# Rebuilding the front of a four-part transformer kernel: load order, expert-weight split and the position stage

### What is the reference?

```python
def _L0_attn_ref(x, ln_g, ln_b, Wq, bq, Wk, bk, Wv, bv, Wp, Wo, bo, u_bias, v_bias):
    ...
    xn = (x - mu) / jnp.sqrt(var + 1e-05) * ln_g + ln_b
    q = (xn @ Wq + bq).reshape(B, S, H, dh)
    ...
    p = (pe @ Wp).reshape(S, H, dh)
    content = jnp.einsum('bihd,bjhd->bhij', q + u_bias, k)
    pos = jnp.einsum('bihd,jhd->bhij', q + v_bias, p)
    pos = _relative_shift(pos)
    attn = jax.nn.softmax((content + pos) * scale, axis=-1)
...
x = x + _L0_attn_ref(_layernorm(x, axis=-1), ...)
x = x + _L0_ffn_ref(_layernorm(x, axis=-1), ...)    # experts W1, W2: m_w1, m_w2 (and split halves)
x = x + _L1_attn_ref(_layernorm(x, axis=-1), ...)   # c_wq, c_wk, c_wv (and split halves)
x = x + _L1_ffn_ref(_layernorm(x, axis=-1), ...)
```

### What was edited?

The tokens, the position tables and 13 tensors of the first layer's attention are loaded first, and only they are waited for by the first matmuls. The three narrow weights are split behind the position projection; the other 22 constants are issued in the second block, ahead of the writes. ScalarE's high halves of the two expert weights move to portions 20 and 40 of the second block, VectorE's low half of the first to portion 40, and GpSimd's of the second into the second block too. The stacks are made at portions 0, 5, 10 and 15 and not all ahead of portion 0, in two pairs of PSUM banks. The first two heads are read back as soon as their own writes and those of the slot that they overwrite have landed, without the wait for all writes; that wait comes behind them. The full diff:

```diff
--- before.py
+++ after.py
@@ -108,6 +108,8 @@
 
 WRITTEN = {3: 14, 5: 15}
 SPLIT = ("c_wq", "c_wk", "c_wv", "m_w1", "m_w2")
+NARROW = SPLIT[0:3]
+FIRST = ("a_lng", "a_lnb", "ident", "sel_q", "sel_k", "a_bq", "a_u", "a_v", "a_bk", "a_wq", "a_wk", "a_wv", "a_bv")
 
 
 
@@ -153,6 +155,9 @@
     for _ in letters_:
         BANKS.append(ring_[len(BANKS) % 2])
 AHEAD = ("AD" * NU)[0:NU]
+STACKED = (0, 5, 10, 15)
+STACK_BANKS = ((2, 0), (5, 6))
+WIDE = (20, 40)
 AHEAD_BANKS = [(1, 3)[u_ % 2] for u_ in range(NU)]
 
 
@@ -225,6 +230,7 @@
         swapped = tuple(ctx.enter_context(nc.semaphore("c_swapped_%d" % u)) for u in range(2))
         x_loaded = ctx.enter_context(nc.semaphore("x_loaded"))
         out_stored = ctx.enter_context(nc.semaphore("out_stored"))
+        first_loaded = ctx.enter_context(nc.semaphore("first_loaded"))
         consts_loaded = ctx.enter_context(nc.semaphore("consts_loaded"))
         narrow_loaded = ctx.enter_context(nc.semaphore("narrow_loaded"))
         up_loaded = ctx.enter_context(nc.semaphore("up_loaded"))
@@ -401,21 +407,22 @@
             act.wait_ge(*after(b, "f_xt_pe", 0))
             act.activation(xt[:], bank(at), ACT.Identity, bias=k["a_lnb"][:], scale=k["a_lng"][:]).then_inc(sem["f_xt_act"], 1)
 
-        CONSTS = 16 * (len(held) + 2)
+        CONSTS = 16 * (len(held) - len(FIRST))
+        FIRSTS = 16 * (len(FIRST) + 2)
         rows_of = "o (a p) d -> p (o a) d"
 
         with nc.Block() as block:
             @block.sync
             def _(sp):
+                sp.dma_start(xin[:], ins["x"][0:1].rearrange(rows_of, p=P)).then_inc(x_loaded, 16)
+                sp.dma_start(wpc, ins["wp_cols"]).then_inc(first_loaded, 16)
+                sp.dma_start(pet, ins["pe_t"]).then_inc(first_loaded, 16)
+                for name in FIRST:
+                    sp.dma_start(held[name][:], ins[name]).then_inc(first_loaded, 16)
                 for name in staged:
                     sp.dma_start(staged[name], ins[name]).then_inc(loaded[name][0], 16)
-                for name, tile in held.items():
-                    sp.dma_start(tile[:], ins[name]).then_inc(consts_loaded, 16)
-                sp.dma_start(wpc, ins["wp_cols"]).then_inc(consts_loaded, 16)
-                sp.dma_start(pet, ins["pe_t"]).then_inc(consts_loaded, 16)
-                sp.dma_start(xin[:], ins["x"][0:1].rearrange(rows_of, p=P)).then_inc(x_loaded, 16)
-                sp.wait_ge(setup_pool, 2)
-                sp.wait_ge(setup_dve, len(SPLIT) - 1 + 5 + G)
+                sp.wait_ge(setup_pool, 3)
+                sp.wait_ge(setup_dve, 5 + G)
                 for q in range(HG):
                     sp.dma_start(pz[32 * q:32 * q + 32, q:AH_:HG, 1:S + 1], compact[32 * q:32 * q + 32, :, :]
                                  ).then_inc(positions_spread, 16)
@@ -423,56 +430,55 @@
             @block.gpsimd
             def _(pool):
                 pool.memset(half[:], -0.5).then_inc(setup_pool, 1)
+                pool.memset(qv[:, :, S:S + 4], 0.0).then_inc(setup_pool, 1)
+                pool.wait_ge(setup_pool, 2)
                 pool.memset(pz[:], 0.0).then_inc(setup_pool, 1)
-                pool.memset(qv[:], 0.0).then_inc(setup_pool, 1)
+                first_rstd(pool, 0, 0)
+                first_rstd(pool, 0, 1)
                 pool.memset(xo[:], 0.0).then_inc(setup_pool, 1)
-                pool.wait_ge(setup_dve, 2)
                 pool.memset(va[:], 0.0).then_inc(setup_pool, 1)
                 pool.wait_ge(setup_pool, 5)
                 pool.memset(va_rows[:, :, :, ADH:ADH + 1], 1.0).then_inc(setup_pool, 1)
-                pool.wait_ge(setup_act, len(SPLIT))
-                pool.tensor_tensor(split["m_w2"][:, 1, :], staged["m_w2"], split["m_w2"][:, 0, :], ALU.subtract).then_inc(setup_pool, 1)
-                first_rstd(pool, 0, 0)
-                first_rstd(pool, 0, 1)
-                pool.wait_ge(setup_pool, 7)
+                pool.wait_ge(setup_pool, 6)
 
             @block.scalar
             def _(act):
-                for name in staged:
-                    act.wait_ge(*loaded[name])
-                    act.activation(split[name][:, 0, :], staged[name], ACT.Copy).then_inc(setup_act, 1)
                 for g in range(G):
                     act.wait_ge(setup_pe, g + 1)
                     act.activation(phi[g], bank(1 + g), ACT.Copy).then_inc(setup_act, 1)
+                for name in NARROW:
+                    act.wait_ge(*loaded[name])
+                    act.activation(split[name][:, 0, :], staged[name], ACT.Copy).then_inc(setup_act, 1)
                 first_copy(act, 0, 0)
 
             @block.tensor
             def _(pe):
-                pe.wait_ge(consts_loaded, CONSTS)
+                pe.wait_ge(first_loaded, FIRSTS)
                 for g in range(G):
                     pe.matmul(bank(1 + g), wpc[:, g, :], pet, start=True, stop=True).then_inc(setup_pe, 1)
                 first_transpose(pe, 0, 0)
 
             @block.vector
             def _(dve):
-                for i, name in enumerate(list(staged)[:-1]):
-                    dve.wait_ge(setup_act, i + 1)
-                    dve.tensor_tensor(split[name][:, 1, :], staged[name], split[name][:, 0, :], ALU.subtract).then_inc(setup_dve, 1)
-                dve.wait_ge(consts_loaded, CONSTS)
                 dve.wait_ge(x_loaded, 16)
                 first_stats(dve, 0, xin, 0)
+                dve.wait_ge(first_loaded, FIRSTS)
                 dve.tensor_tensor(bqu[:], k["a_bq"][:], k["a_u"][:], ALU.add).then_inc(setup_dve, 1)
                 dve.tensor_tensor(bqv[:], k["a_bq"][:], k["a_v"][:], ALU.add).then_inc(setup_dve, 1)
                 dve.tensor_tensor(hk[:], k["a_bk"][:], k["sel_k"][:].to_broadcast([P, G]), ALU.mult).then_inc(setup_dve, 1)
-                dve.wait_ge(setup_dve, len(SPLIT) + 1)
+                dve.wait_ge(setup_dve, 2)
                 dve.tensor_tensor(hqu[:], bqu[:], k["sel_q"][:].to_broadcast([P, G]), ALU.mult).then_inc(setup_dve, 1)
                 dve.tensor_tensor(hqv[:], bqv[:], k["sel_q"][:].to_broadcast([P, G]), ALU.mult).then_inc(setup_dve, 1)
                 first_norm(dve, 0, xin, 0)
                 for g in range(G):
-                    dve.wait_ge(setup_act, len(SPLIT) + g + 1)
+                    if g == 2:
+                        first_norm(dve, 0, xn, 1)
+                    dve.wait_ge(setup_act, g + 1)
                     dve.scalar_tensor_tensor(out=compact[:, g, :], in0=phi[g], scalar=k["sel_k"][:], in1=bank(1 + g),
                                              op0=ALU.mult, op1=ALU.add).then_inc(setup_dve, 1)
-                first_norm(dve, 0, xn, 1)
+                for i, name in enumerate(NARROW):
+                    dve.wait_ge(setup_act, G + i + 1)
+                    dve.tensor_tensor(split[name][:, 1, :], staged[name], split[name][:, 0, :], ALU.subtract).then_inc(setup_dve, 1)
 
         nums = sorted(t.num for t in sem.values())
         nc.all_engine_barrier(sems_to_clear=range(nums[0], nums[-1] + 1))
@@ -577,41 +583,70 @@
         with nc.Block() as block:
             @block.sync
             def _(sp):
+                for name, tile in held.items():
+                    if name not in FIRST:
+                        sp.dma_start(tile[:], ins[name]).then_inc(consts_loaded, 16)
                 for h in range(AH_):
                     a_write(sp, 0, h, AHEAD)
-                a_read_ahead(sp, 0)
+                sp.wait_ge(written[0], 16)
+                sp.wait_ge(written[1], 16)
+                sp.wait_ge(written[3], 16 * SLOT.count(3))
+                a_read(sp, 0, sem["a_ahead"])
+                a_read(sp, 1, sem["a_ahead"])
+                for u in range(4):
+                    sp.wait_ge(written[u], 16 * SLOT.count(u))
+                sp.wait_ge(consts_loaded, CONSTS)
                 sp.wait_ge(sem["a_ahead"], 16 * 2)
+
+            @block.gpsimd
+            def _(pool):
+                pool.wait_ge(setup_act, G + len(SPLIT))
+                pool.tensor_tensor(split["m_w2"][:, 1, :], staged["m_w2"], split["m_w2"][:, 0, :], ALU.subtract).then_inc(setup_pool, 1)
+                pool.wait_ge(setup_pool, 7)
 
             @block.scalar
             def _(act):
-                for g in range(G):
-                    a_high(act, 0, g, 0, 2)
-                    a_high(act, 0, g, 1, 0)
                 for u in range(NU):
+                    if u in STACKED:
+                        g = STACKED.index(u)
+                        a_high(act, 0, g, 0, STACK_BANKS[g % 2][0])
+                        a_high(act, 0, g, 1, STACK_BANKS[g % 2][1])
+                    if u in WIDE:
+                        name = ("m_w1", "m_w2")[WIDE.index(u)]
+                        act.wait_ge(*loaded[name])
+                        act.activation(split[name][:, 0, :], staged[name], ACT.Copy).then_inc(setup_act, 1)
                     if AHEAD[u] == "A":
                         a_ext_act(act, 0, u, AHEAD, AHEAD_BANKS)
 
             @block.vector
```

(32 more changed lines are left out.)

### What did one profiled run look like?

One profiled execution on the slowest core, in us unless ns is written; L12 is line 12 of the kernel. 1 busy time (PEld: TensorE's weight loads), 2 busy tenths in 40 slices (PEclk: granted clock), 3 DMA queues, 4 the chain that ended last, 5 costly groups with the idle time before them and its releaser, 6 DMA issues.

```text
span 2569.0 us, 44770 instructions
## 1 busy us (share of the span) xinstructions
PE 2160.6 (84%) x15656; PEld 1294.9 (50%) x15656; DVE 1775.4 (69%) x4849; ACT 1743.8 (68%) x3533; POOL 730.0 (28%) x731
## 2 busy tenths in 40 slices
PE   3678879889888889889798898888888888987887
PEld 1235635456454555446455564545644464554644
DVE  3466676856967678766777668685697767864593
ACT  3366657866777667777577676786677766874764
POOL 3000254003720146003450036301371024600472
PEclk8589989999999999999998999999999999989998
DMA  4763332533243442433316323353414344151010
GB/s 164 327 218 154 142 133 95 188 144 153 98 145 128 185 175 72 168 148 144 148 59 217 160 119 123 113 169 164 164 72 168 134 170 160 67 191 39 16 56 5
DMA packets 121808, 352.92 MB, mean 137 GB/s; under 512 B 11112, under 2 KB 21488, under 8 KB 104944
## 3 DMA queue, kind: packets, MB, share of 16 engines
q1 hardware_dynamic: 121584, 350.06, 36.4%
HBM read 146.07 MB, written 169.87 MB: 123 GB/s over the span
## 4 chain that ended last, share of the span: by engine, by line
PE 49%; ACT 19%; DVE 15%; issue 9%; POOL 1%; DMA 1%; SPq 0%; DVEq 0%; ACTq 0%; POOLq 0%
PE ps L1411 6%; PE ps L1585 5%; PE ps L1496 4%; PE ps L1424 4%; PE ps L1498 4%; PE ps L1497 4%; PE ps L1533 3%; ACT v L821 3%; DVE ps L1057 3%; ACT pt L893 3%; PE ps L1571 2%; PE ps L482 2%; DVE pt L1169 2%; PE ps L1596 2%; DVE ext L1191 2%
## 5 line engine op out<-in xcount | busy, mean ns | idle before, releaser
L821 ACT ACTIVATE v<-ps,mx 128x512 f32<-128x512 f32 x416 | 277.4, 690 | 90.4 <-DVE mx L1057 89.0
L1411 PE MATMUL ps<-k_ident,v 128*128 128x128 f32 x1664 | 245.8, 294 | 40.4 <-ACT v L821 15.3
L893 ACT ACTIVATE pt<-pt,mn 128x128 f32<-128x128 f32 (+3 forms) x512 | 279.7, 551 | 0.0
L778 POOL TENSOR_TENSOR pt<-pt 128x512 f16<-128x512 f32 x128 | 149.9, 1173 | 439.8 <-ACT pt L974 439.8
L1411 PEld LDWEIGHTS ps<-k_ident,v 128*128 128x128 f32 x1664 | 194.9, 149 | 151.5 <-ACT v L821 56.6
L751 POOL TENSOR_SCALAR pt<-pt,inv 128x128 f32<-128x128 f32 (+1 forms) x256 | 198.3, 786 | 227.4 <-DVE inv L1178 227.4
L1057 DVE CUSTOM_DVE_ANT_0 ps<-ps,work 128x512 f32<-128x512 f32 x352 | 235.1, 713 | 31.9 <-PE ps L1397 31.9
L1169 DVE CUSTOM_DVE_ANT_0 pt<-ps,k_mask_s 128x128 f32<-128x128 f32 (+3 forms) x512 | 231.3, 481 | 31.8 <-PE ps L1533 28.8
L1571 PE MATMUL ps<-k_ident,pt 128*128 128x128 f32 x1280 | 210.9, 295 | 23.2 <-DVE ext L1191 16.2
L527 PE MATMUL ps<-pz,qv 128*128 128x128 f16 (+2 forms) x768 | 187.3, 272 | 50.7 <-ACT ext L542 16.3
L971 ACT ACTIVATE pt<-ps,k_m_b 128x512 f16<-128x512 f32 x256 | 176.8, 691 | 62.3 <-PE ps L1498 62.3
(11 more groups left out here) (214 smaller groups left out, 5306.1 us busy)
## 6 DMA issues: line engine op xcount, KB each, us to landing
work<-spill SPq DMA_DIRECT2D x88, 1024.0 KB, 5.1
spill<-ext SPq DMA_DIRECT2D x64, 1280.0 KB, 4.7
spill<-v SPq DMA_DIRECT2D x32, 1280.0 KB, 4.8
spill<-work SPq DMA_DIRECT2D x32, 1280.0 KB, 4.6
ext<-spill SPq DMA_DIRECT2D x40, 1024.0 KB, 5.0
work<-work SPq DMA_DIRECT2D x256, 128.0 KB, 2.0
pt<-in_m_w SPq DMA_DIRECT2D x2, 2048.0 KB, 12.0
xin<-in_x SPq DMA_DIRECT2D x8, 256.0 KB, 2.8
```

The lines of the kernel that those rows point to most:

```text
L821: act.activation(score_rows(h)[:, i, :], bank((i + 2) % 4), ACT.Exp, bias=mx[:, h % 2, i, 0:1], scale=-1.0).then_inc(sem["a_exp_act"], 1)
L893: act.activation(p_, p_, ACT.Exp, bias=mn[:, h % 4, i:i + 1], scale=-1.0, accum_out=total[:, h % 4, i:i + 1]).then_inc(sem["c_exp_act"], 1)
L1411: last = pe.transpose(bank(4 + j % 2)[:, blk(i)], score_rows(h)[:, i, blk(j)], ident[:])
```

### How fast was the old version?

| what | value |
| --- | --- |
| time, median of 3 (lowest to highest) | 2572.98 us (2570.5 to 2574.82) |
| profiled execution: time, span | 2570.61 us, 2569.0 us |
| TensorE, VectorE, ScalarE, GpSimd busy | 84%, 69%, 68%, 28% of the span |
| mean granted TensorE clock | 0.947 |
| first block: its first matmul | 32.97 us |
| second block: first query projection, first portion, last portion's end | 45.8, 63.5, 122 us |
| third block: its first matmul | 137.1 us |
| writes of a head to DRAM | 1280 KB each, 64 of 4.7 us, 32 of 4.8 us, 32 of 4.6 us (issue to landing) |

### Did it help?

Faster: a run takes 0.67% less time than it did.

The changed kernel takes 2557.3 us (median of 5, 2546.58 to 2561.57) against 2572.11 us (median of 5, 2568.08 to 2574.82) for the kernel before, timed together: ratio 0.9933, 95% interval 0.9916 to 0.9951. That is 14.8 us less; 14 us had been forecast. The profiled execution took 2559.09 us, span 2557.3 us, at a mean granted clock of 0.940, against 0.947 before.

What follows compares the result with a forecast made beforehand. Ahead of the loop, loads were taken to bound the first block and the two-bank ring the second; -21 + 10 + 2 - 2 - 3 = -14 us, with the loop unchanged, gave 2559 us, range 2549 to 2567.

Steps and rivals of the forecast that it cites:

- The first block: Ahead of the second block: bound by its loads; with the needed ones first, the second block starts near 25 us, 21 us less.
- the 13.5 us: First block, first matmul to first projection: 12.85 us before, taken as 13.5 with the three narrow splits inside.
- 43 transfers at 0.45 us each: First block's loads before the change: the queue issues 43 transfers at about 0.45 us each.
- The splits among the portions: Second block: two ScalarE copies and a VectorE subtraction, 11.7 us, stop the two-bank ring; 10 us counted as added.
- The stacks: Second block: interleaving them gains nothing, as projections and evacuations stand in the same three queues; 2 us added.
- the halved clock: Second block: the interleaved stacks' fp32 projections and evacuations were taken to run at the halved clock.
- The catching up: Second block: writes keep the DMA engines at 0.92, so a stall lets them catch up; 2 us less.
- The 22 constants: Second block: their loads, 10 us of issuing, hide behind the first heads.
- One sum of the prediction: Second block's ring: from 15 evacuations in 10 us, 80 portions were said to need about 58 us.
- The read-back: End of the second block: issued at once, it overlaps the last writes; 3 us less.

### Why was the prediction right?

**Main cause.** The third block starts 17.8 us earlier (119.3 and not 137.1 us), because the first block no longer makes the norm and the position projection wait for 43 transfers and for the split of 4 MB of expert weights: the first projection comes at 24.0 us and not at 45.8 us, 21.8 us earlier. The second block gives 6.3 us of it back (82.9 and not 76.6 us), and the read-back at its end gains 2.3 us. It takes both halves of the change. With the new load order alone, the kernel took 2574.1 us against 2573.5 us, its third block starting at 138.8 us; with all of the change but the load order it started at 127.5 us, 9.6 us earlier than before; with both at 119.3 us.

**The first block, forecast at 21 us less, measured at 21.8 us.** Sixteen transfers issued by 8 us and landed by 11 or 12 us was right (last issue at 7.9 us, first matmul at 11.7 us), and the 13.5 us from there to the first projection were 12.3 us. The prediction put it down to the loads, though. The trace of before already held the other half: splits that ran hidden behind the loads. With the load order alone they were bare, and the norm waited for them: VectorE was in them until 28.3 us, then a GpSimd subtraction of 7.9 us stood until 36.8 us ahead of the norm's power on its engine. Moving this one instruction to the second block brought 7.5 us. One reading was off without harm: 43 transfers at 0.45 us each are 19 us, while the queue of the kernel before issued for 28.9 us; two of its issues stood for 3.95 and 3.27 us.

**The splits among the portions, forecast at +10 us, measured at +5.4 us.** This is the term that was most mis-sized. The mechanism was right: the two banks are filled in turn, and a stop of one evacuating engine stops both soon. While ScalarE copied for 3.6 us, VectorE evacuated one more portion and then stood for 2.59 us. But the prediction added up the three lengths (11.7 us) and counted 10 of them. The first copy cost 1.9 us, since VectorE's one more portion and ScalarE's own pauses took up the rest. The second copy and VectorE's subtraction of 4.4 us stood at the same portion and ran side by side; together they cost 3.5 us. With these three instructions back at the end of the first block the same two places took 2.0 and 3.5 us less, and the third block started at 117.0 us, 2.3 us earlier than in the changed kernel. So spreading these splits was no part of the gain.

**The stacks, forecast at +2 us, measured at +0.9 us, out of two parts that the prediction did not have.** Making them in two pairs of banks gains 4.8 us. TensorE gets through four stacks in 11.15 us and not in 17.7 us, and by portion 19, when ScalarE and VectorE have caught up, 4.8 us are left of it. Putting them among the portions costs 5.7 us: 3.6 us by laying bare the wait told of next, and 2.1 us more. With all stacks made ahead of the portions, in the pairs, the third block started at 113.0 us and the kernel took 2546.4 us, its ratio to the kernel before 0.9895. No run changes the pairs of banks alone; the 4.8 us come from this kernel against the one before, ahead of the first split. The prediction had set the interleaved stacks at the halved clock, and that did not hold either: from 34.90 to 56.30 us, with three of the stacks among the portions, the granted clock was 0.90.

**A wait that was not forecast, 3.6 us.** The four transfers that spread the position tables are issued at 19.3 us behind 4 MB of expert weights in the same queue and land in 8.1 us each, where they took 3.2 us before. The first portion waits for them until 32.0 us, with its queries ready at 28.3 us. With the expert weights issued behind them it started at 28.3 us and the third block 3.8 us earlier. Together, +5.4 +5.7 -4.8 makes the 6.3 us by which the second block up to its last evacuation grew.

**The catching up, forecast at 2 us less, measured at nothing.** The writes to DRAM were to use each stop of the portions, so that later portions wait less. But from portion 45 on, behind both stops, the kernels keep the same pace: 26.03 us to portion 79 before, 26.02 us after. The 22 constants cost nothing visible, as forecast: from portion 7 to 19 the kernel with all stacks ahead took 8.36 us (41.10 to 49.46) and the kernel before, without these loads, 8.36 us too (68.78 to 77.14). One sum of the prediction does not follow, and enters no term: 15 evacuations in 10 us make 53 us for 80 portions and not 58; in the kernel before they took 58.9 us.

**The read-back, forecast at 3 us less, measured at 2.3 us.** It is issued 0.5 us behind the last evacuation and not 5.5 us, but its two first transfers of 1 MB then land in 8.8 us (median) and not 6.2 us, with the last writes under way. So of 5.0 us 2.3 us are kept. No run isolates it.

**The sum.** The terms were -21 +10 +2 -2 -3 = -14 us for the time ahead of the loop; they measured -21.8 +5.4 +0.9 +0 -2.3 = -17.8 us. The timed -14.8 us lies closer to the forecast than its terms do, because the loop took 6.1 us more in the profiled execution, at a granted clock of 0.95 and not 0.96, with 13 us more of TensorE's busy time for the same instructions. Over eight profiled kernels whose loops are the same the loop scattered from 2429.6 to 2440.8 us. In the seven other kernels, of which four hold all of the new front but one part, the median time less the third block's start lies within 3 us, at 2433.3 to 2436.3 us, and only in the changed kernel, with 5 runs, is it 2438.0 us. So the scatter of the loop, which goes with the granted clock, is the likely cause of the missing 3 us, and the agreement to 1 us is partly luck: the mechanism of the large term was right, the split term was about twice too large, and the loop's scatter hid the difference.

### What carries over to other kernels?

Before loads are put in another order, look for what ran hidden behind them, on every engine: it is bare once the loads come early, and the reordering alone may gain nothing. Work that is not wanted in a stage goes where its engines and the ring of banks it shares are idle, not among evacuations that alternate over two banks; there 5.4 of 11.7 us came back on the path. The price of such an insertion is not its length: read it from the trace as the time between two evacuations around it, and count insertions that run side by side on two engines once. A term can be near its forecast and still hold two large errors, as the stacks did (-4.8 and +5.7 us). In a queue, small transfers that someone waits for are issued ahead of the megabytes that nobody needs yet.

### What did the runs show of the hardware?

A VectorE addition of 128x4 elements, 0.12 us when alone, lasted 7.47 us while a GpSimd subtraction with two SBUF inputs ran, and ended with it. The other way round, the GpSimd subtraction took 9.61 us and not 7.92 us when it started at 75.60 us, 1.8 us before a VectorE subtraction of 4.42 us ended. VectorE's evacuations out of PSUM kept their 0.69 us under it, and its statistics instructions ran on at 29.06 us. The Trainium skill, SBUF — State Buffer, section "Who interferes with whom", says that the port pair which VectorE and GpSimd share is an exclusive lock, that a VectorE instruction with two SBUF inputs contends with a GpSimd instruction that reads SBUF, and that one with at most one SBUF input, outside the two-port modes, does not contend. This case's traces agree on all three, by the lengths above.

The spread's transfers of 128 KB landed in 8.1 us (median) when issued behind 4 MB of the same queue and in 3.2 us when issued ahead of them. The Trainium skill, DMA: Bandwidth & Descriptors, section "Queues, rings and completion order", says that on each transfer engine descriptors are consumed in ring order; the two medians are in keeping with that.
